# One-hot weights of 64 columns for the segment sums, with a cost plan for counts and dense blocks in three banks

## The edit

- The one-hot (`W`) has 64 columns instead of 40 and becomes the weights of the segment matmuls; the messages are the moving side. Even blocks write partitions 0 to 63 of `psT`, odd ones 64 to 127. ScalarE copies the two halves to SBUF (`halves`), and one more float32 matmul against `fold` adds them and turns the result back (`total`).
- Counts run at 1.6 groups a step instead of 1.2.
- The dense blocks of a step are chosen by estimated TensorE time (`PE_STEP` and the constants beside it) instead of a number of blocks, several runs may begin in one step, and from two steps after the last count the runs go round three banks.
- The last two chunks together, instead of the last alone, are left to the final pass, as one unit for each slab.
- In a step `total`, the first dense blocks and the second part of the counts now come ahead of the first transposes.
- Source and destination indices are held in a ring of 24 steps; the room in SBUF, with parts of the count buffers, gives every slab its own `ys`. Eleven of the 13 are loaded in the last eleven steps. The range check of the destinations is made per eight steps.

```diff
-W = 40
+W = 64
+IDR = 3
-CRATE = 1.2
+CRATE = 1.6
+LAST = 2
+PE_STEP = 9.6
+PE_GROUP = 5.0
+PE_COUNT = 1.7
+PE_BLOCK = 0.66
+PE_NODE = 0.6
+BANKS = 3
     def budget(self, g):
+        nodes = sum(k in (0, 2, 4, 14, 16) for p in range(POS) for c, k in self.due.get((g, p), []))
         if g >= self.G:
-            return 4
-        n = len(self.cgs[g])
-        return (7, 5, 3)[n]
+            return PE_STEP - PE_GROUP
+        return PE_STEP - PE_GROUP - PE_COUNT * len(self.cgs[g]) - PE_NODE * nodes
+    def banks(self, g):
+        return 1 if g < self.cg_step[-1] + 2 else BANKS
...
-        while any(c != last_c for s, c in left) or cur:
+        while any(c < last_c for s, c in left) or cur:
             room = self.budget(g) + spare
-            spare = 0
-            while room > 0:
+            while room >= PE_BLOCK:
                 if not cur:
-                    if self.blocks.get(g):
-                        spare = min(room, 3)
+                    n = self.banks(g)
+                    if ended[turn % n] >= g:
                         break
...
-                room -= 1
+                if not cur:
+                    ended[turn % n] = g
+                    turn = (turn + 1) % n
+                room -= PE_BLOCK
+            spare = min(room, 2.0)
             g += 1
...
+        self.chunks.append((self.chunks[last_c][0], sum(n for t, n in self.chunks[last_c:])))
         for s in range(self.SL):
...
-            self.blocks["final", s] = self.start(s, cs, left)
+            self.blocks["final", s] = self.start(s, [self.C], left)
...
-        YR = 4
-        ys = [ea_sb[k // 2][:, (k % 2) * 4:(k % 2) * 4 + 4, :] for k in range(YR)]
+        EARLY = 11
+        ys = [lr[:, (4 + k) * 512:(5 + k) * 512] for k in range(6)] + [cb_r[:, k * 512:(k + 1) * 512] for k in range(6)]
+        ys = [y.rearrange("p (t d) -> p t d", d=D) for y in ys] + [ea_sb[0][:, 0:4, :]]
...
+            def halves(g):
+                act.wait_ge(s_seg, g + 1)
+                if g >= 2:
+                    act.wait_ge(s_tot, g - 1)
+                nc.scalar.copy(half_sums[g % 2][:, :], psT[:, 0:D]).then_inc(s_half, 1)
...
             def sums(g, base):
-                dve.wait_ge(s_seg, g + 1)
+                dve.wait_ge(s_tot, g + 1)
...
-                    ins = nc.tensor.matmul(psA[:, 0:W], xg[g % XB][:, j, :], hot[g % 2][:, j, :], start=j == 0, stop=j == J - 1)
+                    q = W * (j % 2)
+                    ins = nc.tensor.matmul(psT[q:q + W, 0:D], hot[g % 2][:, j, :], xg[g % XB][:, j, :], start=j < 2,
+                                           stop=j >= J - 2, skip_group_check=True)
                 ins.then_inc(s_seg, 1)
+
+            def total(g):
+                pe.wait_ge(s_half, g + 1)
+                if g == 0:
+                    pe.wait_ge(s_fold, 1)
+                nc.tensor.matmul(psA[:, 0:W], half_sums[g % 2][:, :], fold[:, :], start=True, stop=True).then_inc(s_tot, 1)
...
                 counts_(0)
+                if 1 <= g <= G:
+                    total(g - 1)
+                denses(0)
+                counts_(1)
                 if g + 1 < G:
                     transposes(g + 1, 0)
                 for c, k in plan.due.get((g, 0), []):
                     stage(0, c, k)
-                counts_(1)
-                denses(0)
+                counts_(2)
+                denses(1)
                 if g + 1 < G:
                     transposes(g + 1, 1)
                     project(g + 1, 0)
                 for c, k in plan.due.get((g, 1), []):
                     stage(0, c, k)
-                counts_(2)
-                denses(1)
+                counts_(3)
                 if g + 1 < G:
                     project(g + 1, 1)
-                counts_(3)
                 for c, k in plan.due.get((g, 2), []):
                     stage(0, c, k)
                 denses(2)
```

More of the change, by code:

```diff
@@ L147, in dense_at @@
         cur = []
-        g = spare = 0
-        self.first_run = {}
-        last_c = self.C - 1
-        while any(c != last_c for s, c in left) or cur:
+        g, spare = 0, 0.0
+        last_c = self.C - LAST
+        self.bank = []
+        ended = [-1] * BANKS
+        turn = 0
+        while any(c < last_c for s, c in left) or cur:
             room = self.budget(g) + spare
-            spare = 0
-            while room > 0:
+            while room >= PE_BLOCK:
                 if not cur:
-                    if self.blocks.get(g):
-                        spare = min(room, 3)
+                    n = self.banks(g)
+                    if ended[turn % n] >= g:
                         break
@@ L165, in dense_at @@
                         break
+                    self.bank.append(turn % n)
                     cur = self.start(slab, best, left)
                 self.blocks.setdefault(g, []).append(cur.pop(0))
-                room -= 1
+                if not cur:
[3 more added lines that the diff above has]
+            spare = min(room, 2.0)
             g += 1
@@ L171, in dense_at @@
         self.tail = max(g, self.last_node + 1, self.G)
+        self.chunks.append((self.chunks[last_c][0], sum(n for t, n in self.chunks[last_c:])))
         for s in range(self.SL):
-            cs = sorted(c for t, c in left if t == s)
+            left -= {(s, c) for c in range(last_c, self.C)}
             self.final[s] = len(self.runs)
-            self.blocks["final", s] = self.start(s, cs, left)
+            self.blocks["final", s] = self.start(s, [self.C], left)
         assert not left
@@ L270, in program @@
         ea_sb = [sb(f"ea{b}", [P, J, D]) for b in range(2)]
-        YR = 4
-        ys = [ea_sb[k // 2][:, (k % 2) * 4:(k % 2) * 4 + 4, :] for k in range(YR)]
+        EARLY = 11
+        ys = [lr[:, (4 + k) * 512:(5 + k) * 512] for k in range(6)] + [cb_r[:, k * 512:(k + 1) * 512] for k in range(6)]
+        ys = [y.rearrange("p (t d) -> p t d", d=D) for y in ys] + [ea_sb[0][:, 0:4, :]]
         eaT = [sb(f"eaT{h}", [P, JH, P]) for h in range(H)]
         hot = [sb(f"hot{b}", [P, J, W]) for b in range(2)]
-        src_all = sb("src_all", [P, G, J], I32)
-        dst_all = sb("dst_all", [P, G, J], I32)
+        src_all = sb("src_all", [P, IDR * IDX, J], I32)
+        dst_all = sb("dst_all", [P, IDR * IDX, J], I32)
+        ranges = sb("ranges", [P, 2, -(-G // IDX)])
+        half_sums = [sb(f"half_sums{b}", [P, D]) for b in range(2)]
+        fold = sb("fold", [P, W])
         rel = dst_all[:, :, :].bitcast(F32)
@@ L377, in program @@
         s_seg = sem("s_seg")
+        s_half = sem("s_half")
+        s_tot = sem("s_tot")
+        s_fold = sem("s_fold")
         s_acc = sem("s_acc")
@@ L398, in program @@
         T = {n: sem(f"t_{n}") for n in ["w", "z", "sq", "v", "sd", "rs", "o"]}
-        t_y = [sem(f"t_y{b}") for b in range(YR)]
+        t_y = [sem(f"t_y{b}") for b in range(3)]
         t_out = [sem(f"t_out{b}") for b in range(ZR)]
         f_chk = sem("f_chk")
+        f_rng = sem("f_rng")
         f_chkp = sem("f_chkp")
@@ L453, in ring, with place @@
             return 16 * (k // n + 1)
+        def place(g):
+            return g % (IDR * IDX)
         def arrived(k):
@@ L466, in program @@
                         for plane in (1, 0) for a in range(0, BT, 4)]
-        chunk_of_slab = [max(c for c, (t, n) in enumerate(plan.chunks) if t * P < min(N, (s + 1) * SLAB))
+        chunk_of_slab = [max(c for c, (t, n) in enumerate(plan.chunks[:C]) if t * P < min(N, (s + 1) * SLAB))
                          for s in range(SL)]
@@ L490, in program @@
         bank_of, before_in_bank = {}, {}
-        tail_banks = [psD, psC[0], psC[1], psT]
+        run_banks = [psD, psC[0], psC[1]]
+        tail_banks = run_banks + [psT]
         seen = {}
         for r_ in range(len(plan.runs)):
-            k_ = (r_ - plan.final[0]) % 4 if r_ >= plan.final[0] else 0
+            k_ = (r_ - plan.final[0]) % 4 if r_ >= plan.final[0] else plan.bank[r_]
             bank_of[r_] = tail_banks[k_]
@@ L516, in indices @@
                 a, b = k * IDX, min((k + 1) * IDX, G - 1)
-                sp.dma_start(src_all[:, a:b, :],
+                at = place(a)
+                sp.dma_start(src_all[:, at:at + b - a, :],
                              src[a * GE:b * GE].rearrange("(g p j) -> p g j", p=P, j=J)).then_inc(d_src[k % 2], 16)
-                sp.dma_start(dst_all[:, a:b, :],
+                sp.dma_start(dst_all[:, at:at + b - a, :],
                              dst[a * GE:b * GE].rearrange("(g p j) -> p g j", p=P, j=J)).then_inc(d_dst[k % 2], 16)
                 if k == NCH - 1:
-                    sp.dma_start(src_all[:, G - 1, :], edges(src, E - GE)).then_inc(d_src[k % 2], 16)
-                    sp.dma_start(dst_all[:, G - 1, :], edges(dst, E - GE)).then_inc(d_dst[k % 2], 16)
+                    last = place(G - 1)
+                    sp.dma_start(src_all[:, last, :], edges(src, E - GE)).then_inc(d_src[k % 2], 16)
```

(47 more changed lines are left out.)

## The computation

```python
# layer 0
msg  = relu(x[src] + edge_attr @ We.T + be)
aggr = segment_sum(msg, dst, num_segments=6250)
h = (1.0 + eps) * x + aggr
h = relu(batchnorm(h @ W1.T + b1))
h = h @ W2.T + b2
x = layernorm(x + relu(layernorm(h) * ln_g + ln_b + x))
# layer 1
aggr_out = segment_sum(x[src] @ W, dst, num_segments=6250)
x = layernorm(x + aggr_out + x @ W_self)
```

## Baseline

| | before |
|---|---|
| median of the timed runs | 2227.5 us |
| profiled execution, its own time | 2223.57 us |
| profiled execution, span | 2221.7 us |
| mean granted TensorE clock | 0.919 |
| PE busy | 1842.4 us (83%) |
| DVE busy | 1190.1 us (54%) |
| ACT busy | 909.9 us (41%) |
| POOL busy | 1561.5 us (70%) |

### One profiled run, no edit

How to read it: one execution, slowest core, us unless ns; L and a number is a source line. 1 busy time by engine, 2 the same in 40 slices (tenths; PEclk the granted TensorE clock), 3 DMA queues, 4 the chain that set the end, 5 groups by cost and what they waited for, 6 DMA issues and landing times. The chain is left out here.

```text
span 2221.7 us, 37400 instructions
## 1 busy us (share of the span) xinstructions
PE 1842.4 (83%) x13947; PEld 1515.2 (68%) x13947; DVE 1190.1 (54%) x1841; ACT 909.9 (41%) x1881; POOL 1561.5 (70%) x1642
## 2 busy tenths in 40 slices
PE   5587877887877888887798899898899998788685
PEld 4577767767776767777687677777677766666543
DVE  6565655755655655655665655665665622312425
ACT  2254444544544445444444444454444422222203
POOL 6777777777777777777777777777777777766300
PEclk9788888898898999998999999999999999899898
DMA  7555555555465556565566667566586765566356
GB/s 218 169 155 158 163 159 168 168 159 182 145 185 186 172 169 216 176 189 160 162 210 198 190 195 242 188 208 215 172 236 216 225 181 156 155 172 178 98 126 159
DMA packets 356442, 398.70 MB, mean 179 GB/s; under 512 B 126142, under 2 KB 290490, under 8 KB 355618
## 3 DMA queue, kind: packets, MB, share of 16 engines
q1 hardware_dynamic: 287586, 208.46, 31.8%
q0 software_dynamic: 52544, 108.57, 18.1%
q10 hardware_dynamic: 16128, 79.21, 9.3%
HBM read 306.54 MB, written 89.55 MB: 178 GB/s over the span
## 5 line engine op out<-in xcount | busy, mean ns | idle before, releaser
L683 POOL DMA_INDIRECT xg<-x_plus_be,src_all x1568 | 1494.5, 953 | 506.4 <-issue 470.5
L791 ACT CAST cb_r<-psC 128x392 f16<-128x392 f32 x784 | 370.1, 488 | 576.5 <-PE psC L1462 560.2
L1414 PE MATMUL psM<-WeT,eaT 128*128 128x128 f32 x3232 | 489.6, 301 | 113.5 <-DVE xg L1134 111.6
L1414 PEld LDWEIGHTS psM<-WeT,eaT 128*128 128x128 f32 x3232 | 455.1, 215 | 144.6 <-issue 130.5
L1526 PE MATMUL psD<-pn,parts_r 128*128 128x512 f16 (+1 forms) x1884 | 468.7, 388 | 74.4 <-DVE acc L1168 63.4
L1462 PE MATMUL psC<-lr 128*128 128x196 f16 x3136 | 399.2, 258 | 22.0 <-DVE lr L1154 22.0
L767 ACT COPY eaT<-psT 128x512 f32<-128x512 f32 x404 | 235.7, 583 | 440.4 <-PE psT L1404 439.2
L1425 PEld LDWEIGHTS psT<-hot,xg 128*128 128x128 f32 x3232 | 388.9, 194 | 15.2 <-issue 3.8
L1134 DVE TENSOR_TENSOR xg<-psM,xg 128x512 f32<-128x512 f32 x404 | 259.3, 683 | 235.6 <-DMA xg<-x_plus_be,src_all 235.4
L1425 PE MATMUL psT<-hot,xg 128*128 128x40 f32 x3232 | 385.5, 280 | 0.0
L1404 PE MATMUL psT<-ident,ea 128*128 128x128 f32 x1616 | 274.1, 296 | 125.3 <-DVE acc L1121 72.3
(11 more groups left out here) (157 smaller groups left out, 555.5 us busy)
## 6 DMA issues: line engine op xcount, KB each, us to landing
ea<-in_edge_attr SPq DMA_DIRECT2D x202, 512.0 KB
counts<-cb_r ACTq DMA_DIRECT2D x98, 784.0 KB
pn<-counts SPq DMA_DIRECT2D x132, 512.0 KB
xg<-x_plus_be,src_all POOLq DMA_INDIRECT x1568
pn<-counts SPq DMA_DIRECT2D x12, 384.0 KB
pn<-counts SPq DMA_DIRECT2D x35, 128.0 KB
pn<-in_x SPq DMA_DIRECT2D x2, 1536.0 KB, 15.2
x_plus_be<-pn SPq DMA_DIRECT2D x2, 1536.0 KB
```

Source lines behind the costliest of these rows:

```text
L683: pool.indirect_dma_start(rows_[:, j, :], None, table, bass.IndirectOffsetOnAxis(ap=index[:, j:j + 1], axis=0)).then_inc(signal, 16)
L791: nc.scalar.copy(to, psC[q % 2][:, 0:2 * KEYS].rearrange("p (b t d) -> p b t d", b=2, d=BD)).then_inc(c_ev, 1)
L1414: ins = nc.tensor.matmul(psM[h][:, j * D:(j + 1) * D], eaT[h][:, j, :], WeT[:, :], start=True, stop=True)
```

## Expected

The prediction took GpSimd's gathers to bound the kernel up to about 1930 us, with a backlog of dense work behind. Its terms, 25 + 30 - 10 + 9 - 10 + 20 = 64 us, gave 2163 us, range 2132 to 2200.

## Timing with the edit

Faster: a run takes 1.8% less time than it did.

The changed kernel takes 2186.1 us (median of four runs, 2184.66 to 2191.82) against 2227.4 us for the kernel before: 0.982 times as long, 95% interval 0.980 to 0.984, 41 us less. The profiled execution took 2184.99 us, its span is 2183.3 us.

The account below looks back on a forecast made before the run.

Parts of the forecast that it names:

- a gather costs 1.25 us: Up to about 1930 us: 1568 gathers in 2000 us with 36 us of waits, 1.25 us each, 10.0 us a step.
- a faster segment sum counts little under the gathers: In the gather-bound stretch: segment matmuls cost 1.9 us a step; a narrower weight may save part, but does not count there.
- GpSimd runs without a pause up to about 1930 us: Gathers issue without a pause until then; the 36 us of waits for TensorE lie nearly all in the last steps.
- most of the 36 us goes: 25 us: Gathers' waits for TensorE: counts finishing 40 steps earlier and evenly dealt dense blocks work off the backlog, gaining 25 us.
- the 10 us allowed for counting steps that slip: Steps holding two count groups, VectorE's one-hot 1.78 us a group: a loss of 10 us for steps slipping past 10.0.
- the backlog behind the gathers shrinks by about 30 us: After the gathers: single-bank four-block runs, starting every 3.54 us for 2.78 of work, fill about 60 us; 30 go.
- -10 for its second chunk: Final pass: it takes two chunks for each slab, which takes about 10 us off the gain.
- +9 for the preloaded self rows: Last slabs: with self rows preloaded a slab costs about 2.8 us, thirteen take 36 us against 45, a gain of 9.
- The 20 us for a fuller overlap of node stages and dense work: At the end of the kernel: node stages and dense work overlap more fully, a gain of another 20 us.
- The danger named for the other side: Segment sum's chain over ScalarE, TensorE to VectorE stretches 122 counting steps to 11 us: about 120 us, near 2285; slower 0.10.

## Looking back

### Why the prediction was right on the outcome and wrong in several of its steps

The main cause of the measured 41 us is the new plan of the counts and the dense work. With the old plan put back the changed kernel takes 2278.3 us instead of 2186.1; with the old order of a step in both, the new plan is worth 2217.3 - 2158.7 = 59 us; in the profiled executions 28 us lie ahead of the last gather (it starts at 2064.8 instead of 2093.1 us) and 28 behind it. Within the plan the three banks carry the gain as the kernel stands: with only the banks reduced to one it takes 2272.4 us, slower than the kernel before (2227.3) and within 6 us of the old plan. How much of the 59 us in the old order is theirs was not measured. Against the plan works the new order inside a step, which costs 27.5 us: the changed kernel with the old order takes 2158.7 us. The rest of the change (segment sums, preloaded rows, ring of indices) brings 2227.3 - 2217.3 = 10 us; the segment sums, put back alone in the changed kernel, carry 7. Together -59 + 27.5 - 10 = -41 us.

The forecast was 2163 us with 2132 to 2200; measured 2186.1. The direction and the range held. Of the 64 us of gain forecast the profiled executions show 38.4: 21 are missing ahead of the last gather and 10 in the overlap behind it, while backlog and final pass together brought 5 more than forecast. Point by point:

- That a gather costs 1.25 us and that a faster segment sum counts little under the gathers held. The eight segment matmuls of a step fell from 1.73 us to 1.05 us in the chain of waits; with the old ones put back the kernel is only 6.9 us slower, though these matmuls then keep TensorE busy for 391 us instead of 225. That GpSimd runs without a pause up to about 1930 us held only roughly: of the 35.8 us of waits in the kernel before, 15 lie ahead of 1930 us, 7.5 between 1930 and 2050, and 13 behind. The forecast had nearly all of them in the last steps.
- The step that failed most is "most of the 36 us goes: 25 us", together with the 10 us allowed for counting steps that slip. The waits of the gathers for TensorE rose to 46.6 us, and 40.8 of them now lie between 950 and 1420 us; the last gather came 5.8 us later instead of about 15 earlier. The main reason is the order inside the step, which the forecast did not look at: with the old order the gathers wait 12.1 us and the last one starts at 2064.8 us, 28 us earlier than in the kernel before. What in the order does it is read from the trace: the first dense block of a step now stands ahead of the transposes, and where all runs share one bank it waits for VectorE to empty it, which VectorE reaches only behind that step's messages. Once TensorE stood 6.7 us so, and the next gather waited 10.7.
- That the backlog behind the gathers shrinks by about 30 us held: 61.9 to 30.0 us. 27 blocks fewer after the last step are 18 us of it, 7.4 us are waits for the bank, mostly of 0.78 us ahead of a run, and 2.5 us a low clock at its start; some 4 us stay open.
- The final pass was given -10 for its second chunk and +9 for the preloaded self rows; it went from 43.5 to 41.0 us, so the net was near the forecast. The 9 us had a wrong reading under them: between the two loads of self rows that start 5.4 us apart (2191.56 and 2196.96) stands a third at 2194.30, so a slab already took 2.7 us. VectorE waited 5.1 us in all for self rows, in five waits, and these are gone. A slab now starts every 2.19 us, with six dense matmuls and the product on TensorE; that the two terms cancelled is in part luck, and no run put the old loads back alone.
- The 20 us for a fuller overlap of node stages and dense work had no row behind it. What the traces show in its place is 9.8 us between the last gather and the first dense matmul behind the last segment sum.
- The danger named for the other side sat in the right place, the counting steps, but named the wrong mechanism. The new chain over ScalarE adds a copy of 0.27 us; the old segment sums, without that chain, did not shorten the waits (52.4 us of gathers' waits against 46.6). The higher count rate is a part: at 1.2 groups a step the gathers wait 27 us, but the three banks start only at step 172 and 29 us come back behind the last gather.

How the 27.5 us of the order divide is not settled by a run; none moved the dense block without the counts. Two waits of TensorE go with the new order: up to 1340 us, 35 us for the bank (8 in the old order) and 125 us in short waits of the counts for ScalarE's copies (none in the old order). The trace points to the first: up to 950 us the waits for ScalarE come to 86 us and the gathers wait only 4.9 us (TensorE has less dense work there, which may help), and 31.7 of the gathers' 46.6 us come within 15 us behind a wait for the bank.

For the segment sums, the Trainium skill, TensorEngine Tiling (Array Packing), under When to Use Tiling, advises the same swap of stationary and streaming side with two column tiles where the streamed dimension is at most 64; under Theoretical Speedup it gives up to 2 times. The trace agrees in part: 16 matmul records of 128 float32 columns take 1.83 us in the projection and 1.05 us in the two halves, 1.7 times faster; against the old segment matmuls with their 40 columns, 1.73 us, it is 1.6 times.

TensorE's wait for the bank is also a case of the rule in the Trainium skill, PSUM — Partial Sum Buffer, under Summary: rules for kernel authors, to let a matmul write another bank than the one that is being read; the run with one bank in the new order shows a price here, 86 us.

### What to carry to other kernels

Where work shares one accumulator with a reader on another engine, try it behind the work that the next stage needs before you put it at the head of a step: dense blocks and counts moved ahead of the transposes cost 61 us with one bank all through, and 27.5 with three banks from step 131 of 202 on. Before a reordering is called neutral, follow for the first instruction of the new order what it waits for, and where that releaser stands in its own engine's order. A long total of short waits says little: look for the waits that the bounding engine, here GpSimd, takes over. When two parts of a change act on the same wait, as plan and order do here, only the four combinations tell what each is worth.

### What the runs showed of the hardware

A wait of TensorE can cost more than its length. Behind the waits of 0.78 us for a bank in the kernel before, 12 dense matmuls took 2.76 us at a granted clock of 1.00 (2130 to 2178 us), the 2.4 GHz level; behind a wait of 2.20 us in the one-bank kernel, in a stretch where TensorE had been busy 2.07 of 4.60 us, nine took 4.02 us at a granted clock of 0.50, the 1.2 GHz level, against 2.10 us for nine of the same shape ten microseconds later. The Trainium skill, TensorE: Matmul & The Clock Gate, under What's actually happening, describes these two states with the slower one as the default that activity releases; these rows, with the fall behind the less busy stretch, agree.
